# A fused LayerNorm, causal attention and expert FFN kernel: three blocks joined into one, a second copy of the split halves, the first expert rows loaded by GpSimd, and the bias added in single tiles

## What was changed

The tokens' and routing's programs are moved into the one block that holds experts and attention, with their instructions as they were; each use of another stage's data waits on a semaphore for it. The split halves lie in two copies, one for even and one for odd batches, in the tile `work` instead of `ends`. GpSimd issues the loads of the first four row tiles behind its scatter; TensorE waits for the last w2 only before the first product with w2. The zero rows 48 to 95 of the two stacks come by six DMAs of 16 rows each (before: two DMAs of 16 rows, and a GpSimd memset for rows 64 to 95). The bias is added by VectorE, one row tile in each of 32 expert steps (before: four adds of four row tiles on VectorE and four on GpSimd, in the first steps). The diff, cut, with changes of indentation alone left out:

```diff
@@ tokens_and_routing: the first block (tokens)
-    with nc.Block() as block:
-        @block.sync
-        def _(sp):
+    def tokens_sync(sp):
...
-                sp.dma_start(w1_sb[:, bass.ds(n, 1)], w1_parts[:, bass.ds(n, 1)]).then_inc(experts_loaded, 16)
+                sp.dma_start(w1_sb[:, bass.ds(n, 1)], w1_parts[:, bass.ds(n, 1)]).then_inc(w1_loaded, 16)
...
-            for s in range(2):
-                sp.wait_ge(v_stored[s], 16 * B // 2)
...
-            g.memset(v_aug[:], 1.0)
+        g.memset(v_aug[:], 1.0).then_inc(v_ones_made, 1)
@@ the second block (routing)
-    halves = ends[:, 2 * W:4 * W].bitcast(F16).rearrange("p (i a n) -> p i a n", i=4, a=2)
+    halves = work[:, 2 * W:6 * W].bitcast(F16).rearrange("p (s i a n) -> p s i a n", s=2, i=4, a=2)
...
-    split_stored = [sem(f"split_stored_{i}") for i in range(4)]
+    split_stored = [[sem(f"split_stored_{s}_{part}") for part in range(PARTS)] for s in range(2)]
...
-                    sp.dma_start(split_qk[n, part], halves[:, part]).then_inc(split_stored[part], 16)
-                sp.dma_start(w2_sb[...], env["w2"]...).then_inc(experts_loaded, 16)
+                sp.dma_start(split_qk[n, part], halves[:, s, part]).then_inc(split_stored[s][part], 16)
+            sp.dma_start(w2_sb[...], env["w2"]...).then_inc(w2_loaded, 16)
...
-            sp.wait_ge(rows_loaded, 16 * 6)
...
     def routing_gpsimd(pool):
         pool.wait_ge(zero_stored, 16 * PIECES)
+        pool.wait_ge(xn_kept, B)
...
     def routing_tensor(pe):
+        pe.wait_ge(xt_kept, KC * B)
         project(0, 0, 0)
+        project(0, 0, 1)
         pe.wait_ge(oh_ready, 1)
+        pe.wait_ge(v_kept, 4 * B)
...
     def routing_scalar(act):
+        act.wait_ge(xn_kept, B)
+        act.wait_ge(scaled, 1)
...
-                        at_least(act, split_stored[part], 16 * (2 * i + s))
-                        a.activation(halves[:, part, 0, :], psum[:, BANKS[s][part], :], ACT.Copy,
+                    at_least(act, split_stored[s][part], 16 * i)
+                    a.activation(halves[:, s, part, 0, :], psum[:, BANKS[s][part], :], ACT.Copy,
...
     def routing_vector(dve):
+        dve.wait_ge(v_kept, 4 * B)
...
+    def work_emptied(eng):
+        for s in range(2):
+            eng.wait_ge(v_stored[s], 16 * B // 2)
+            for part in range(PARTS):
+                eng.wait_ge(split_stored[s][part], 16 * B // 2)
+        eng.wait_ge(routed, 1)
@@ experts
+    FIRST_BIAS = 4
     def add_bias(eng, n):
-        now = XN[:, n * TT:(n + 1) * TT, 0:D]
-        eng.tensor_tensor(now, now, bp_row.rearrange("p (o d) -> p o d", o=1).broadcast_to([P, TT, D]), ALU.add)
+        now = XN[:, bass.ds(n, 1), 0:D]
+        eng.tensor_tensor(now, now, bp_row.rearrange("p (o d) -> p o d", o=1), ALU.add)
+
+    def load_rows(eng, u, landed):
+        eng.dma_start(xs[:, u.s], sorted_x[bass.ds(u.n * P, P), :]).then_inc(landed[u.s], 16)
     def sync(sp):
         def step(p, known):
-            if has(known, AHEAD):
+            if has(known, AHEAD) and (known is None or known + AHEAD >= RING):
                 u = p + AHEAD
+                if known is not None and known + AHEAD == RING:
+                    sp.wait_ge(scattered, 16 * NT)
                 at_least(sp, xst_done, u.n - RING + 1)
-                sp.dma_start(xs[:, u.s], sorted_x[bass.ds(u.n * P, P), :]).then_inc(rows_in[u.s], 16)
+                load_rows(sp, u, rows_in)
...
             if known == 2:
-                for stored in env["split_stored"]:
-                    sp.wait_ge(stored, 16 * B)
+                env["work_emptied"](sp)
                 env["load_unit"](sp)
     def gpsimd(pool):
-        nc.gpsimd.memset(env["work"][64:96], 0.0).then_inc(rows_emptied, 1)
-        pool.wait_ge(rows_emptied, 1)
+        for n in range(RING):
+            load_rows(pool, Pos(0, n), rows_first)
...
         def step(p, known):
-            if known is not None and known + AHEAD < B // 2:
-                add_bias(g_, known + AHEAD)
     def tensor(pe):
...
-                pe.wait_ge(rows_in[u.s], 16 * u.i + 16)
+                if known is not None and known + 1 < RING:
+                    pe.wait_ge(rows_first[u.s], 16)
+                else:
+                    pe.wait_ge(rows_in[u.s], 16 * u.i)
...
                 u = p + -1
                 e = expert(u)
                 pe.wait_ge(gelu_done, u.n + 1)
+                if known == 1:
+                    pe.wait_ge(lo_done, PARTS * B)
+                    pe.wait_ge(env["w2_loaded"], 16 * E)
...
-        pe.wait_ge(env["experts_loaded"], 16 * 2 * E)
+        pe.wait_ge(lo_done, PARTS * (B - 1))
+        pe.wait_ge(routed, 1)
     def vector(dve):
-        dve.wait_ge(env["experts_loaded"], 16 * 2 * E)
+        dve.wait_ge(env["w1_loaded"], 16 * E)
+        dve.wait_ge(env["zero_stored"], 16 * env["PIECES"])
+        dve.wait_ge(routed, 1)
+        dve.wait_ge(scattered, 16 * NT)
         def step(p, known):
-            if known is not None and known + AHEAD < B // 2:
-                add_bias(v, B // 2 + known + AHEAD)
...
                 v.bn_aggr(y_mv[:, u.s % 2], y_stats[:, u.s % 2]).then_inc(moments_made, 1)
+            if known is None or FIRST_BIAS <= known < FIRST_BIAS + NT:
+                add_bias(v, p.n - FIRST_BIAS)
@@ attention
     def load_unit(sp):
         for stack in (q_stack, k_stack):
-            sp.dma_start(stack[KROWS:64], all_heads(no_row)).then_inc(unit_loaded, 16)
-        sp.wait_ge(unit_loaded, 16 * 3)
+            for row in range(KROWS, M_ROW, 16):
+                sp.dma_start(stack[row:row + 16], all_heads(no_row)).then_inc(unit_loaded, 16)
+        sp.wait_ge(unit_loaded, 16 * 7)
...
+            tokens_sync(sp)
+            routing_sync(sp)
             experts_sync(sp)
...
+            tokens_tensor(pe)
+            routing_tensor(pe)
             experts_tensor(pe)
+            pe.wait_ge(rows_loaded, ROWS_LOADED)
...
+            tokens_scalar(act)
+            routing_scalar(act)
             experts_scalar(act)
+            act.wait_ge(env["v_ones_made"], 1)
...
+            tokens_vector(dve)
+            routing_vector(dve)
...
+            tokens_gpsimd(pool)
+            routing_gpsimd(pool)
```

More of the change, by code:

```diff
@@ L400, in tokens_and_routing, with turn @@
-    halves = ends[:, 2 * W:4 * W].bitcast(F16).rearrange("p (i a n) -> p i a n", i=4, a=2)
+    def tokens_sync(sp):
+        per_turn = 2 * TT
+        sp.dma_start(XN[:, 0:per_turn, 0:D], x_rows[:, 0:per_turn]).then_inc(x_loaded, 16)
+        sp.dma_start(wqkv_sb[:, :, 0:3 * D], env["w_qkv"].rearrange("(k p) n -> p k n", p=P)).then_inc(w_loaded, 16)
+        with nc.allow_non_contiguous_dma("the gate's weights, transposed: 8 KB"):
+            for k in range(KC):
+                sp.dma_start(wqkv_sb[:, k, 3 * D:], env["gate_w"][:, k * P:(k + 1) * P].rearrange("e p -> p e")).then_inc(gate_loaded, 16)
+        sp.dma_start(XN[:, per_turn:NT, 0:D], x_rows[:, per_turn:NT]).then_inc(x_rest_loaded, 16)
+        w1_parts = env["w1"].rearrange("e (k p) h -> p e k h", p=P)
+        sp.wait_ge(zero_made, 1)
+        zero_rows = sorted_x.rearrange("(n p r) d -> n p (r d)", n=PIECES, p=P)
+        def turn(i):
+            for s in range(2):
+                n = 2 * i + s
+                sp.wait_ge(v_kept, 4 * (n + 1))
+                sp.dma_start(v_all[n], v_st[:, s]).then_inc(v_stored[s], 16)
+                sp.dma_start(zero_rows[n], zero).then_inc(zero_stored, 16)
+                sp.dma_start(w1_sb[:, bass.ds(n, 1)], w1_parts[:, bass.ds(n, 1)]).then_inc(w1_loaded, 16)
+        assert E == B
+        for n in range(B, PIECES):
+            sp.dma_start(zero_rows[n], zero).then_inc(zero_stored, 16)
+        turns(sp, turn)
@@ new lines, in tokens_gpsimd, with turn @@
+    def tokens_gpsimd(pool):
+        chain = Chain(pool, pool_chain)
+        g = nc.gpsimd
+        g.memset(minus_half[:], -0.5).then_inc(consts_made, 1)
+        chain(g.memset(ident[:], 0.0))
+        chain(g.affine_select(out=ident[:], in_=ident[:], compare_op=ALU.not_equal, fill=1.0, base=0,
+                              pattern=[[-1, P]], channel_multiplier=1))
+        g.tensor_copy(ident_h[:], ident[:])
+        g.tensor_copy(ident_b[:], ident[:])
+        g.memset(ones[:], 1.0).then_inc(consts_made, 1)
+        g.memset(unit[:], MAX_UNIT)
+        g.memset(no_row[:], 0.0)
+        chain(g.memset(mask_b[:], 0.0))
+        g.affine_select(out=mask_b[:], in_=mask_b[:], compare_op=ALU.is_ge, fill=MASKED, base=0,
+                        pattern=[[-1, P]], channel_multiplier=1)
+        chain(g.memset(before[:], 1.0))
+        g.affine_select(out=before[:], in_=before[:], compare_op=ALU.is_ge, fill=0.0, base=-1,
+                        pattern=[[1, P]], channel_multiplier=-1)
+        g.iota(from_i, [[-1, E]], base=E, channel_multiplier=0)
+        chain(g.iota(tile_i, [[1, MT]], base=0, channel_multiplier=0))
+        g.tensor_copy(from_e, from_i)
+        g.tensor_copy(tile_f, tile_i).then_inc(consts_made, 1)
```

(186 more changed lines are left out.)

334 lines of the change are left out of this document (64 added, 270 removed).

## The computation

```python
# x: (8, 512, 256); 16 heads of 16; 8 experts of 256 -> 512 -> 256, top-1 routing
xn = layernorm(x)
# attention branch
q, k, v = split(xn @ w_qkv)                         # per head
attn = softmax(causal(q @ k.T / sqrt(16)))          # (8, 16, 512, 512)
s = layernorm((attn @ v) @ w_proj + b_proj + xn) * g1 + be1
# expert branch
probs = softmax(xn @ gate_w.T); top = max(probs); e = argmax(probs)
y = gelu(xn @ w1[e]) @ w2[e] * (top / (top + 1e-8))
g = silu(layernorm(y) * g2 + be2)
out = x + s * g
```

## Baseline

| | |
|---|---|
| time, median of 3 runs | 675.56 us (674.03 to 677.61) |
| the profiled execution, span | 675.4 us |
| TensorE busy | 607.0 us (90%) |
| VectorE busy | 490.0 us (73%) |
| ScalarE busy | 384.3 us (57%) |
| GpSimd busy | 393.3 us (58%) |
| DMA | 77.29 MB, mean 114 GB/s |
| chain that ended last | PE 45%, POOL 13%, ACT 10%, issue 8%, DVE 6%, DMA 6% |

### Profiler output for the unedited kernel

How to read it: one execution, slowest core, us unless ns; L and a number is a source line. 1 busy time by engine, 2 the same in 40 slices (tenths; PEclk the granted TensorE clock), 3 DMA queues, 4 the chain that set the end, 5 groups by cost and what they waited for, 6 DMA issues and landing times.

```text
span 675.4 us, 15527 instructions
## 1 busy us (share of the span) xinstructions
PE 607.0 (90%) x4350; PEld 380.0 (56%) x4351; DVE 490.0 (73%) x1195; ACT 384.3 (57%) x785; POOL 393.3 (58%) x700
## 2 busy tenths in 40 slices
PE   4895999189999999969999999999999999999962
PEld 2683444089988888844445545455455555554521
DVE  5742734565577777779777888888889888988625
ACT  2571234213333333317778697796977968869851
POOL 5440476568888888872322564565555645556563
PEclk9996999679999999988999999999999999999987
DMA  8898499742422222211212223323233132321203
GB/s 261 286 345 246 151 355 323 238 73 76 135 63 65 70 67 62 63 40 32 66 40 81 62 75 95 103 68 99 71 94 101 59 98 71 103 90 30 82 14 125
DMA packets 60954, 77.29 MB, mean 114 GB/s; under 512 B 8786, under 2 KB 49138, under 8 KB 60914
## 3 DMA queue, kind: packets, MB, share of 16 engines
q1 hardware_dynamic: 57842, 68.39, 32.7%
q0 software_dynamic: 3072, 8.41, 3.9%
HBM read 44.59 MB, written 31.36 MB: 112 GB/s over the span
## 4 chain that ended last, share of the span: by engine, by line
PE 45%; POOL 13%; ACT 10%; issue 8%; DVE 6%; DMA 6%; POOLq 1%; DVEq 0%; ACTq 0%; SPq 0%
PE psum L1005 11%; PE psum L990 10%; PE psum L972 7%; ACT region L1084 6%; DMA split_qk<-ends 5%; PE psum L1042 4%; POOL factor L678 4%; POOL ends L688 3%; POOL factor L682 3%; PE psum L973 3%; PE psum L449 2%; PE psum L716 2%; PE psum L1024 2%; DVE mx L1137 2%; PE psum L725 2%
## 5 line engine op out<-in xcount | busy, mean ns | idle before, releaser
L1084 ACT ACTIVATE region<-psum,scales 128x512 f32<-128x512 f32 (+1 forms) x384 | 220.5, 615 | 67.5 <-PE psum L990 63.7
L1137 DVE TENSOR_REDUCE mx<-psum 128x1 f32<-128x512 f32 (+3 forms) x512 | 225.3, 483 | 44.1 <-PE psum L973 39.8
L1235 POOL TENSOR_SCALAR_AFFINE_SELECT region<-region 128x384 f32<-128x384 f32 x128 | 68.0, 531 | 159.7 <-ACT region L1084 159.7
L972 PE MATMUL psum<-work 96*128 96x512 f16 (+3 forms) x512 | 143.0, 307 | 6.1 <-DVE mx L1137 5.7
L990 PE MATMUL psum<-work 98*128 98x512 f16 (+3 forms) x512 | 133.0, 302 | 5.6 <-ACT region L1084 3.4
L973 PE MATMUL psum<-mask_b,ident_b 128*128 128x128 bf16 x512 | 100.8, 223 | 0.0
L1005 PE MATMUL psum<-region,v_aug 128*32 128x512 f32 (+3 forms) x1024 | 96.3, 449 | 2.3 <-POOL region L1237 2.0
L990 PEld LDWEIGHTS psum<-work 98*128 98x128 f16 x512 | 44.5, 97 | 82.0 <-ACT region L1084 73.9
L725 PE MATMUL psum<-region,ends 128*128 x312 | 73.9, 380 | 0.1
L753 ACT ACTIVATE ends<-ends 128x256 f32<-128x256 f32 x39 | 16.3, 417 | 98.1 <-POOL ends L690 98.1
L972 PEld LDWEIGHTS psum<-work 96*128 96x128 f16 x512 | 50.6, 99 | 28.3 <-DVE mx L1137 11.3
(11 more groups left out here) (143 smaller groups left out, 999.1 us busy)
## 6 DMA issues: line engine op xcount, KB each, us to landing
region<-in_w SPq DMA_DIRECT2D x16, 512.0 KB, 6.5
split_qk<-ends SPq DMA_DIRECT2D x32, 256.0 KB, 4.9
work<-split_qk SPq DMA_DIRECT2D x128, 64.0 KB, 2.3
sorted_x<-ends SPq DMA_DIRECT2D x10, 514.0 KB, 6.3
ends<-sorted_x SPq DMA_DIRECT2D x39, 128.5 KB, 2.1
sorted_g<-ends SPq DMA_DIRECT2D x39, 128.0 KB, 1.7
v_all<-work SPq DMA_DIRECT2D x8, 512.0 KB, 5.1
work<-split_qk SPq DMA_DIRECT2D x32, 128.0 KB, 2.4
```

Source lines behind the costliest of these rows:

```text
L972: t_.matmul(psum[:, bank, col:col + n], q_stack[0:M_ROW, h, i * P:n], k_stack[0:M_ROW, h, 0:n], start=True, stop=False)
L1084: a.activation(probs[:, slot, c * T:c * T + n], psum[:, EXP_BANK + (FILLS * h + c) % 2, 0:n], ACT.Exp, scale=scales[:, 2:3]).then_inc(exp_ ...
L1137: last = v.tensor_reduce(mx[:, i, h:h + 1], psum[:, MAX_BANK + c, col:col + (i + 1) * P], axis=AX_X, op=ALU.max)
L1235: g_.affine_select(out=three, in_=three, compare_op=ALU.is_ge, fill=0.0, base=0, pattern=[[0, 3], [1, P]], channel_multiplier=-1)
```

## Expected

DMA traffic was taken to bound the kernel up to the first expert products, TensorE the expert loop later. 675.6 - 7.3 (earlier routing) - 11 (expert start) + 1 (bias adds) = 658 us, range 650 to 667.

## On the chip

Faster: a run takes 1.5% less time than it did.

The changed kernel took 668.01 us (median of 4 runs, 665.14 to 668.92), beside 676.59 us for the kernel before on the same chip. The ratio is 0.985, with a 95% interval of 0.980 to 0.990; of 675.56 us that makes 665.4 us, 10 us less. The profiled executions spanned 665.5 and 675.4 us.

The account below looks back on a forecast made before the run.

Parts of the forecast that it names:

- The head start: Up to the first product with w2: routing starts 7.3 us earlier, and about 11 us are saved behind the last w2.
- Earlier routing: At routing's start: direct waits replace the block end that awaited the V stores, so routing and all behind start 7.3 us earlier.
- The second copy of the halves: In the storing of split halves: ScalarE and VectorE can run ahead, but no bandwidth is added; given no gain.
- The start of the expert steps: Between w2's landing and the first w2 product: only that product may wait for w2; about 11 of 15.3 us saved.
- The single adds in the loop: In the expert loop: 32 bias adds, one a step, mostly fit into VectorE's idle time; 1 us charged in all.
- The feared 0.7 us a step: Slower case, expert loop: adds collide with GpSimd, 0.7 us a step, 22 us over 32 steps, about 680 us; chance 0.06.
- The zero rows: In the loads of the stacks' zero rows: loaded by DMA, they delay only later loads; no term in the sum.

## Afterwards

### Why the prediction was right in direction and too large in size

The forecast was 658 us from 675.6: 7.3 us from routing that starts earlier, 11 us from expert steps that start sooner behind the last w2, and 1 us back for the bias adds. Measured were 0.985 of the time before, which is 665.4 us of 675.6 and inside the range of 650 to 667; the median itself, 668.0 us, lies 1 us above it. So the gain was about 10 us where 17.6 were forecast. It is 1.5% of the time; with a difference counted only from 2% on, this is "the same", to which the forecast gave a chance of 0.04. The head start was forecast almost exactly; the step that failed was the one that said that the zero rows loaded by DMA delay only later loads.

**Main cause of the outcome.** The change brings the first expert product with w2 forward by 18.6 us, from 145.04 to 126.46 us (7.0 us by the earlier routing, 0.8 up to the landing of w2, 10.8 behind it), and then loses 8.6 us in the expert steps. Of these, 6.4 us fall in the first four steps, because SyncE issues one unit row load and six zero row loads, is held by them for 19.2 us (122.66 to 141.81 us), and only then loads the rows of the seventh row tile, for which TensorE then stands idle for 3.47 us. With the upper zero rows emptied by a memset again, so that two zero loads were left, SyncE was held for 8.5 us, the first four steps took 14.94 us instead of 21.30, as before the change, and the span from the start of routing to the last step became 5.1 us shorter.

**Earlier routing: right.** The block end had held VectorE for 7.5 us behind the last logits; the direct wait brought its first reduction from 62.01 to 55.05 us, 7.0 us against 7.3 forecast. That closeness is in part luck of the two executions: in five other runs with the direct wait this reduction stood at 54.70 to 58.27 us. Everything behind came along: the last w2 landed 67.7 us behind that reduction before the change and 66.8 us after. With the wait for the V stores put back alone, the reduction stood at 64.04 us and the kernel took 0.998 of the time before.

**The second copy of the halves: right at nothing, though it did move w2.** The forecast gave it no gain. With one copy put back the first step's product came 1.3 us sooner, about as much as this span moved (1.1 us) in a run that changed nothing ahead of it; the span from the start of routing to the last step grew by 0.9 us. Yet the last w2 was issued 4.4 us earlier with two copies, and landed 3.0 us earlier behind the start of routing. The first product could not use that: it ran 4.6 us behind the landing with two copies, and with one it waited for w2 for 0.41 us. The stage is near full with DMA traffic either way: between 80 and 120 us the DMA share was 0.96 to 1.05 before and 1.02 to 1.08 after. The Trainium skill, page "DMA: Bandwidth & Descriptors", section Specifications, gives a limit of about 358 GB/s from HBM for each core; this stage's windows of 10 us at 315 to 356 GB/s agree with it.

**The start of the expert steps: right in size, with two causes.** From w2's landing to the first step's product it was to be 11 us less; it was 10.8 (15.4 to 4.6 us, from the landing by the trace to the start of that product). The forecast had that product alone wait for w2; in fact nothing waited for w2 any more, and the product stood behind the first rows, which TensorE had at 119.44 us, and a first product with w1 that was still slow, 3.41 us instead of 1.95, in a stretch (120 to 125 us) whose granted clock was 0.57, near the lower of the levels of 1.2 and 2.4 GHz. With the wait for w2 alone put back the first step came 4.4 us later, with the wide bias adds alone put back 7.3 us later. The adds are dear through their neighbour: three of VectorE's wide adds took 3.50 us before the change, beside GpSimd's memset. In the run with the wide adds put back, two took 1.2 us each, and the third, which stood beside GpSimd's four, took 9.78 us and ended 1.1 us behind the last of them. The Trainium skill, page "SBUF — State Buffer", section "SBUF: two separate sides", has it that VectorE and GpSimd share one pair of ports under an exclusive lock, also for a VectorE operation with two SBUF inputs against a GpSimd one that reads SBUF. By that rule adds on the two engines can't run at once; these traces agree, with 9.78 us for one add beside adds that read SBUF, and 1.2 us beside a memset that reads nothing.

Yet the spread adds won nothing at the end: with the wide ones back, the span from the start of routing to the last step took 227.40 us, and 227.56 us without. The 7.3 us that they gained at the first step went into the wait for tile 6 and into the loop.

**The single adds in the loop: right.** 1 us was charged; without the adds the steps from the thirteenth on took 100.65 us instead of 102.05, that is 1.4 us; four other runs that had the adds took 101.32 to 101.54, so it is 0.7 to 1.4 us. VectorE ended up at 33.49 us busy of 40, and TensorE at 39.28. The feared 0.7 us a step was 0.05 at most.

**The zero rows: wrong.** Six loads of 256 KB and a unit load were counted as traffic that only delays what is loaded later. But what is loaded later includes the rows of the next tiles: SyncE issues the rows of tile 6 (the seventh) behind the wait, in program order. The kernel before showed the price: SyncE issued one unit load and two zero loads from 133.16 us on and its next load, these rows, only at 141.68, 8.5 us later. There it cost nothing, as TensorE took them up much later:

```profile
141.68 0.34 SPq L644 DMA_DIRECT2D ends<-sorted_x  x1
...
157.97 0.38 PE L707 MATMUL psum<-ident,ends 128*128 128x128 f32 x2
```

That is 16.3 us, of which 2.0 were for the load to land, so 14.3 us were spare. The change made TensorE need them 18.6 us earlier, while the unit load began only 10.5 us earlier, and the four more loads, 1 MB, held SyncE for 10.6 us more: 14.3 - 8.1 - 10.6 is 4.4 us too late, an estimate from these rows, and 3.47 us were measured, with the steps ahead slower by 1.0 us. The 1 MB in 10.6 us is 99 GB/s. Two windows of the changed kernel (length, busy time and instructions of PE, PEld, DVE, ACT and POOL, then granted clock, DMA share, GB/s) show the DMA engines nearly full at that low rate, and at three times the rate in the loads at the kernel's start:

```profile
2.50:5.00 2.50, 0.00 (x0) 0.00 (x0) 0.00 (x0) 0.00 (x0) 2.20 (x10) 1.00 0.94 307
134.00:138.00 4.00, 3.67 (x26) 3.23 (x25) 2.15 (x5) 1.38 (x4) 2.88 (x6) 1.00 0.89 100
```

The size of the packets is not the cause: in both windows they were of about 1 KB (749 of them for 0.77 MB at the start, 402 for 0.39 MB later), but the loads at the start go from HBM to 128 partitions. The Trainium skill, page "SBUF — State Buffer", section "Door 1: The DMA port swizzle", measures 104 GB/s for a 1 MiB transfer on partitions 0 to 15, through 4 of the 16 ports. The zero loads read 16 partitions and write 16, and this trace agrees, with 98 to 100 GB/s. By the page's figure the sum would have had, as an estimate, 1 MB at 104 GB/s, some 10 us more in which SyncE is held.

**What the stall was made of.** Of the first four steps, three took 12.2 us instead of 11.2, and the fourth took 9.07 instead of 3.74. Only 3.47 us of these 5.3 are idle time. The rest is mostly the clock: the window from 140 to 150 us was granted 0.83, a mean between the levels of 1.2 and 2.4 GHz, the sixteen matmuls behind the stall took 3.25 us instead of 1.95, and the eight behind them 2.28 instead of 1.89. In the run without bias adds TensorE idled 1.77 us at the same place and the sixteen took 1.95 us.

**What stays open.** 2.0 us were lost from the thirteenth step to the last, and the bias adds explain 0.7 to 1.4. The slowing of the first three steps came with the six zero loads and was gone with two of them left, but what in those loads holds VectorE is not shown. With the V stores awaited, 3.4 us more passed between routing's start and the first step than in the changed kernel, which is not explained. Issuing the rows of tile 6 ahead of the unit load, with all zero rows by DMA, was not tried. Whether the low rate of the zero loads comes from the 16 partitions that they read, from the 16 that they write, or from a source in SBUF, no run separates.

### What to carry to other kernels

When a change moves work ahead, go through each engine's program from the new start and ask what must now be there earlier than before; a wait of 8.5 us in an issuing engine that cost nothing became 19.2 us in front of data that was needed sooner. Move an operation from an engine to a DMA only after asking how many partitions it touches and which loads stand behind it in the same program. And price an experiment by landmarks in the trace where whole times scatter by 0.5%.

### What the runs showed of the hardware that was not expected

- Loads between SBUF tiles that read and write 16 partitions moved 98 to 100 GB/s while the DMA engines' share was 0.85 to 0.89. Packets of the same 1 KB, loaded into 128 partitions, moved 307 GB/s at 0.94, and the stage of stores, w2 loads and scatter 356 GB/s at 1.05.
- Wide VectorE adds took 1.2 us each beside a GpSimd memset; one that met four GpSimd adds in a row was held through all four and took 9.78 us. The w1 copy of 128x1024 took 3.33 us beside GpSimd's memset, ending 0.5 us behind it, 2.66 us beside GpSimd's adds, and 0.69 alone.
- While the zero loads ran, VectorE stood still 1.62 to 1.66 us ahead of each of three w1 copies, whose first instruction reads the tile's expert number from partition 0 (0.95 to 2.4 us in the other runs with six zero loads). With two zero loads, a gap of 0.96 us stood ahead of the copy at their end and none ahead of the next.

One such gap, in brackets, in the timeline of the changed kernel:

```profile
130.86 0.69 DVE L772 COPY o_sb<-region 128x1024 f32 x1 [1.62 <-PE psum L714]
```
